# Order of ScalarE's work behind a column group in the attention front

## The diff under test

In ScalarE's loop over the groups, the exponentials move from the first place behind a group to the last, behind the state's copy and the outputs' eviction. All calls, tiles and waits stay as they are; only their order on ScalarE differs.

```diff
@@ -538,12 +538,12 @@
                         squares(s + 2)
                 for n in range(n_start, QL + 2):
                     take(n)
-                    for j in e_at.get(n, []):
-                        exps(j)
                     for j in hb_at.get(n, []):
                         state_bf(j)
                     for j in oe_at.get(n, []):
                         out_bf(j)
+                    for j in e_at.get(n, []):
+                        exps(j)
                 exps(NJ - 4)
                 take(QL + 2)
                 out_bf(NJ - 6)
```

## What the kernel has to compute

```python
# attention, per sequence; NH = 16 heads, DK = DV = 128, s = 2048 tokens, H = 2048
xl = layernorm(x)
q = silu(xl @ Wq) * DK ** -0.5
g = log_sigmoid(xl @ Wf)
k = 1 - exp(g)
v = xl @ Wi
for t in range(s):                       # a state h of 128 x 128 for each head
    h = h * exp(g[t])[:, None] + outer(k[t], v[t])
    o[t] = q[t] @ h
x = x + rms_norm(o) @ Wo                 # rms_norm multiplies by g_weight
# feed-forward
xl = layernorm(x)
e = argmax(softmax(xl @ gate_w.T)); w = its probability
x = x + w * ((silu(xl @ w_gate[e].T) * (xl @ w_up[e].T)) @ w_down[e].T)
```

## Baseline

| what | value |
|---|---|
| median of three executions | 4135.4 us |
| profiled execution: time, span | 4134.72 us, 4133.2 us |
| spans of the eight cores | 4087.4 to 4133.2 us |
| mean granted clock of TensorE, by core | 0.981 to 0.986 |
| TensorE busy over the span | 3898.3 us (94%) |
| ScalarE, VectorE busy over the span | 1097.2 us (27%), 1456.5 us (35%) |
| 150 to 640 us: TensorE, ScalarE, VectorE busy | 447.06, 253.61, 268.37 of 490 us |
| 640 to 860 us: TensorE, ScalarE, VectorE busy | 203.19, 116.06, 118.50 of 220 us |
| granted clock, 150 to 640 us and 640 to 860 us | 0.99 and 0.98 |

### One profiled run, no edit

How to read it: one execution, slowest core, us unless ns; L and a number is a source line. 1 busy time by engine, 2 the same in 40 slices (tenths; PEclk the granted TensorE clock), 3 DMA queues, 4 the chain that set the end, 5 groups by cost and what they waited for, 6 DMA issues and landing times.

```text
span 4133.2 us, 59658 instructions; the slowest of 8 cores (4087.4 to 4133.2 us)
## 1 busy us (share of the span) xinstructions
PE 3898.3 (94%) x22992; PEld 2143.5 (52%) x22992; DVE 1456.5 (35%) x2724; ACT 1097.2 (27%) x1380; POOL 513.3 (12%) x567
## 2 busy tenths in 40 slices
PE   6799999989948999999999999999999999999998
PEld 3555555544414444444444444656575656656564
DVE  5555555566640213212122021232323232332313
ACT  4355555561212000000000001333232323323232
POOL 1000000000021111111111111211111111111114
PEclk9899999999978999999999999999999999999999
DMA  7111111135978999999999999897777777777775
GB/s 126 31 32 32 32 32 32 32 63 147 181 157 162 153 168 166 164 162 170 166 153 153 152 167 178 169 179 143 146 145 153 151 141 146 148 130 141 131 135 153
DMA packets 87923, 539.22 MB, mean 130 GB/s; under 512 B 11568, under 2 KB 11952, under 8 KB 33088
## 3 DMA queue, kind: packets, MB, share of 16 engines
q0 software_dynamic: 74960, 489.95, 65.9%
q1 hardware_dynamic: 12688, 45.46, 5.2%
HBM read 937.68 MB, written 44.62 MB: 238 GB/s over the span
## 4 chain that ended last, share of the span: by engine, by line
PE 69%; issue 1%; ACT 0%; another core or an unknown queue 0%; DVE 0%; POOL 0%; ACTq 0%; POOLq 0%; DVEq 0%
PE py L1477 23%; PE pg L1456 21%; PE pu L1462 21%; PE pu L1448 3%; ACT xs L1287 0%; PE pg L1418 0%; PE pg L1484 0%; DVE yac L1402 0%; POOL out_s L1226 0%; ACT L46 0%; ACTq L1284 0%; POOLq L1272 0%; DVEq L1393 0%; POOLq L1225 0%
## 5 line engine op out<-in xcount | busy, mean ns | idle before, releaser
L1456 PE MATMUL pg<-xs,wsl 128*128 128x512 bf16 (+1 forms) x4096 | 816.6, 352 | 1.4 <-ACT xs L1287 1.4
L1462 PE MATMUL pu<-xs,wsl 128*128 128x512 bf16 (+1 forms) x4096 | 816.6, 352 | 0.0
L1477 PE MATMUL py<-wsl,hb 128*128 128x512 bf16 x3584 | 782.9, 380 | 5.7 <-DVE yac L1402 5.7
L1384 DVE TENSOR_TENSOR hb<-tmp,pu 128x384 bf16<-128x384 bf16 (+1 forms) x320 | 185.9, 581 | 1468.0 <-PE pu L1462 1446.6
L1195 POOL DMA_INDIRECT wsl<-wall,idxw x384 | 369.0, 961 | 2405.6 <-PE pu L1462 1455.8
L1318 ACT ACTIVATE tmp<-pg 128x384 bf16<-128x384 f32 (+1 forms) x320 | 163.2, 510 | 1675.5 <-PE pg L1456 1675.4
L1462 PEld LDWEIGHTS pu<-xs,wsl 128*128 128x128 bf16 x4096 | 400.7, 98 | 374.1
L1456 PEld LDWEIGHTS pg<-xs,wsl 128*128 128x128 bf16 x4096 | 400.8, 98 | 370.1 <-issue 1.5
L1477 PEld LDWEIGHTS py<-wsl,hb 128*128 128x128 bf16 x3584 | 350.7, 98 | 426.7 <-issue 8.6
L1402 DVE SCALAR_TENSOR_TENSOR yac<-py,tabu,yac 128x512 f32<-128x512 f32 x476 | 356.9, 751 | 458.0 <-PE py L1477 444.0
L1296 ACT COPY cpw<-wsl 128x4096 bf16 x96 | 346.2, 3606 | 308.7 <-PE py L1477 270.1
(11 more groups left out here) (165 smaller groups left out, 2802.0 us busy)
## 6 DMA issues: line engine op xcount, KB each, us to landing
xt<-x_tm SPq DMA_DIRECT2D x16, 768.0 KB, 13.4
x_d<-xt SPq DMA_DIRECT2D x16, 768.0 KB
xb<-x_fm POOLq DMA_DIRECT2D x16, 512.0 KB, 40.6
wq<-wqh POOLq DMA_DIRECT2D x16, 512.0 KB, 5.0
wi<-wip POOLq DMA_DIRECT2D x8, 1024.0 KB, 8.3
wf<-wfh POOLq DMA_DIRECT2D x16, 512.0 KB, 6.0
xln_d<-xlt SPq DMA_DIRECT2D x16, 512.0 KB
xb<-wod POOLq DMA_DIRECT2D x6, 1024.0 KB, 24.9
```

The source lines that it names most:

```text
L1384: v.tensor_tensor(dst, tmp4[n % 2][:, 0:w * 128], up, ALU.mult).then_inc(s_hm, 1)
L1456: mm = t.matmul(pg[n % 2][:, 0:w * 128], wt[:, k * 128:(k + 1) * 128], xv[:, k, ts], start=(k == 0), stop=(k == NK - 1))
L1462: mm = t.matmul(pu[n % 2][:, 0:w * 128], wt[:, H + k * 128:H + (k + 1) * 128], xv[:, k, ts], start=(k == 0), stop=(k == NK - 1))
L1477: mm = t.matmul(py[y % 4][:], hb[:, h0:h0 + 128], wt[:, c * 512:(c + 1) * 512], start=(c == 0), stop=(c == FC - 1))
```

## Forecast, written ahead of the run

The prediction took TensorE to set the pace in the front, partly waiting for ScalarE. Removing 57.9 us of waits from 4135.4 us gave 4077.5 us; with 3 us left for returns it predicted 4081 us, range 4064 to 4108.

## Measured

The edit saved 1.6% of the run time.

| what | before | after |
|---|---|---|
| median of six executions each | 4279.53 us | 4064.47 us |
| lowest of them | 4125.05 us | 4053.35 us |
| ratio, 95% interval | | 0.9838 (0.9816 to 0.9861) |
| profiled execution: time, slowest span | 4134.72, 4133.2 us | 4066.91, 4065.4 us |
| spans of the eight cores | 4087.4 to 4133.2 us | 4028.7 to 4065.4 us |

Three of the six executions before (4423.66 us and more) and one of the six after (4177.69 us) were disturbed, and the ratio leaves them out. On the 4129 us of the other three before (the mean of 4125.05, 4135.4 and 4126.9) it makes 4062 us: the change takes 67 us, 57 to 76 us by the interval. The forecast was 4081 us, 54 us less than 4135.4, with a lower end of 4064 us. So the time moved in the direction forecast, by a quarter more than forecast, and ends 2 us under the range.

The account below looks back on a forecast made before the run.

Parts of the forecast that it names:

- TensorE sets the pace in the front, and waits for the squares and the state: Front, 150 to 860 us: TensorE busy about nine tenths, waiting for ScalarE 45.9 us before square sums, 12.0 us before outputs.
- State and outputs fit into ScalarE's idle time, so the exponentials are hardly pushed: ScalarE behind a v group: 1.67 us of work fills 1.65 us of idle time; exponentials start within 0.1 us of before.
- The sum of 57.9 us: TensorE's front waits for squares (45.9 us) and copied state (12.0 us), all taken off 4135.4 us, giving 4077.5 us.
- 3 us of returns: Front: allowance of 3 us for scores or updates that may wait, as VectorE's decay, exponentials and scaling have less slack.
- The other side: Run of f, v groups: VectorE's chain sets the pace; 1.67 us for about 28 pieces, 4182 us; no chance of its own.
- Everything behind the front moves up with it: Kernel behind the front: claimed to start earlier by TensorE's removed wait, which lies on the path; no separate size.

## Review

### Why the forecast had the right direction and too small a size

The main cause of the measured gain, 67 us of 4129 (ratio 0.9838, 0.9816 to 0.9861), is that TensorE no longer waits for ScalarE in the attention front. Between the first and the last square sums its idle time fell from 60.9 to 6.9 us on a core with full granted clock in both kernels; that is 54 of the 63.7 us by which this stretch shortened there. The forecast was 4081 us with a lower end of 4064 us, and 4062 us came.

- **TensorE sets the pace in the front, and waits for the squares and the state.** Right. The profile's row of TensorE's waits for the squares, 45.9 us, vanished and that of the waits for the copied state fell from 12.0 to 3.1 us. With the outputs' eviction alone moved ahead of the exponentials the stretch fell from 737.8 to 702.4 us, with the state's copy alone to 720.8 us, with both to 671.0 us.
- **State and outputs fit into ScalarE's idle time, so the exponentials are hardly pushed.** Right, with more room than said. The forecast had 1.67 us of work in 1.65 us of idle time; after the change 1.02 us of idle time were left behind that work, because TensorE delivered the v group ahead of it earlier: ScalarE waited 1.65 us for it and not 2.70 us.
- **The sum of 57.9 us.** This is the step that failed: the forecast added up two rows of waits and took them as the whole cost of the waits. The stretch alone gave 63.7 us on a core at full clock and 66.8 us on core 0, and the whole kernel 67 us (57 to 76 us). Three terms were missing or mis-sized. A further 6 us of the miss is no fault of this sum: the forecast started from 4135.4 us, and the ratio goes by a mean of 4129 us.
  - A stall costs TensorE more than its row. A step from one square sum to the next with a row of 1.82 us took 1.98 us longer than without the stall, and a whole head with rows of 4.06 us took 4.65 us longer. With the granted clock at 1.00 on both sides TensorE's busy time fell by 9.7 us for the same matmuls, and this excess lies in the steps with a stall or right behind one: ahead of the last head the 14 other steps kept their length within 0.01 us. About 0.17 us of it a stall is the row starting late, and 0.13 us a slower start behind each wait for the squares (0.23 against 0.10 us). The page Perfetto Trace Analysis of the Trainium skill (section Tensor Engine Instruction) says that a matmul's end is estimated by the profiler and not observed. The trace agrees with a row that starts too late: the step lost 0.16 us more than the row.
  - On four cores (0, 3, 6 and 7) the clock gave some 3.5 us back: core 0 at a mean granted clock of 0.99 was busy 3.5 us longer than core 1 at 1.00, in the kernel before. After the change the clock is 1.00 on six cores. On cores 4 and 5 it is 0.99, and their stretch shrank by 62.4 and 58.7 us only.
  - Ahead of that stretch, where the first pieces start, a single wait for the squares in front of the outputs fell from 5.5 to 1.9 us, and the granted clock rose from 0.85 to 0.94. The 33.2 us from the first transposes to the first square sums became 26.9 us on core 0, and 31.8 us became 26.9 us on core 1. I had not counted it, though the waits of the kernel before show it. Against these stand 3.1 us of the state's row that I counted and that stayed.
- **3 us of returns, because VectorE's loop would get less slack.** They came in small part: TensorE's waits in front of scores and updates grew by 1.2 us, and the weight loads of the updates, which had no idle time in the stretch before, have 2.9 us in seven places. The loop is near. With the squares computed twice, 0.66 us more of ScalarE's work a piece, the new order lost 8.2 us, and the idle time of those loads, each released by VectorE's masked scores, grew from 2.9 to 9.7 us.
- **The other side, that this loop sets the pace and each pushed exponential delays it, 4182 us.** Refuted. The forecast's rival had TensorE's waits as a symptom. But the same added activation, a second computation of the squares, costs 51.6 us with the exponentials first and 8.2 us with them last.
- **Everything behind the front moves up with it.** Right within the scatter: from the last transposes of the front to the end core 0 took 3179.0 us before and 3184.7 us after, core 3 took 3162.1 and 3156.5 us, core 1 3183.2 and 3187.0 us.

The three terms in the stretch are measured for a core as wholes: 54.0 us idle, 9.7 us busy at full clock, 3.5 us clock. That the 9.7 us belong to the stalls is read from the lengths of the steps; no run of its own tests it. With what lies ahead of the stretch the front gave 69 us on core 1 and 73 us on core 0, within the 57 to 76 us of the whole kernel.

### What to carry to other kernels

On an engine that works its list in order, put the work whose inputs are ready ahead of the work that will wait, above all where the first of them is what the busiest engine waits for. The idle time in front of the waiting instruction is the room for it: here 1.65 us held 1.67 us of work, and the waits that came up elsewhere in exchange were about 1 us. Take the recovered wait from the distance between two equal landmarks with and without a stall (1.98 us) and not from the wait row alone (1.82 us), and move both halves of a pair of waits together: on one core they gave 35.4 us (the outputs' eviction) and 17.0 us (the state's copy) alone, and 66.8 us together. Look also for the same releaser in other rows: the wait of 5.5 us for the squares in front of the outputs stood in the same list as the 45.9 us.

### What the runs showed of the hardware

Longer stalls of TensorE went with a lower granted clock. With the squares computed twice in the old order, TensorE was idle for 11% of the stretch (89.5 of 789.4 us) and the clock was 0.96; before, idle for 8%, 0.99 on core 0 and 1.00 on core 1; with either half of the change, idle for 5 to 7% and 0.99 to 1.00; after, idle for 1%, 1.00. With the clock at 0.96 the same matmuls took 22.6 us more busy time, beside 29.0 us of added idle time. In that kernel the clock behind one wait of 2.35 us was 0.50, the lower of the two levels (1.2 GHz), and behind another of 2.36 us nothing was lost. Two cores of the kernel after do not fit the order: idle for 1% as the others, they had 0.99, lost before 231 us. The page TensorE: Matmul & The Clock Gate of the Trainium skill (section What's actually happening) says that a quiet TensorE is throttled to 1.2 GHz and that activity releases it to 2.4 GHz. But for those two cores, the order of these kernels by idle share and by clock agrees with it.
